# A two-layer graph network: GpSimd's indirect transfers without staging copies

## What was changed

GpSimd's programs in the three stages are written out instead of looped, so that every address is a constant. The scatters of the placing read the record buffer itself, with no copy into `rec_out`, and their indices lie in a buffer for all 98 groups. ScalarE writes the destination, as an integer, into a free column of the record; the gathers of scoring and of the edge stage take their offsets from that column of the sorted records, with no copies on GpSimd and no index operation on VectorE. The semaphores of these copies and turns go.

```diff
-C_ATTR, C_DST, C_SL, C_ID = 8, 10, 11, 12
+C_ATTR, C_DST, C_SL, C_ID, C_ROW = 8, 10, 11, 12, 13
@@ load_edges
-            pool.memset(e.rec[:, :, C_ID + 1:R], 0.0).then_inc(s_rcopy, 1)
+            pool.memset(e.rec[:, :, C_ROW + 1:R], 0.0).then_inc(s_rcopy, 1)
             act.activation(e.rec[:, :, C_DST], e.ids["dst"][:, :], ACT.Copy).then_inc(s_rcopy, 1)
+            act.activation(e.rec[:, :, C_ROW].bitcast(I32), e.ids["dst"][:, :], ACT.Copy).then_inc(s_rcopy, 1)
@@ place_and_project
-        idx = sb("row_idx", [P, 2, PG], I32)
-        out = sb("rec_out", [P, 2, PG, R], F32)
+        idx = sb("row_idx", [P, IT, PG], I32)
-                    wait_count(dve, s_sent[b], 16 * PG * i)
-                    dve.scalar_tensor_tensor(out=idx[:, b, :], in0=chunk[:, :], scalar=-float(NT - 1), in1=line[:, :],
+                    dve.scalar_tensor_tensor(out=idx[:, bass.ds(g, 1), :].rearrange("p g k -> p (g k)"), in0=chunk[:, :], scalar=-float(NT - 1), in1=line[:, :],
                                              op0=ALU.mult, op1=ALU.add).then_inc(s_idx, 1)
-                def record(g, b, j):
-                    pool.tensor_copy(out[:, b, j, :], e.rec[:, bass.ds(g * PG + j, 1), :].rearrange("p t r -> p (t r)")
-                                     ).then_inc(s_rec, 1)
-
-                def send(i, b):
-                    g = 2 * i + b
-                    wait_count(pool, s_sent[b], 16 * PG * i)
-                    record(g, b, 0)
+                for g in range(IT):
                     pool.wait_ge(s_idx, g + 1)
                     for j in range(PG):
-                        if j + 1 < PG:
-                            record(g, b, j + 1)
-                        pool.wait_ge(s_rec, PG * g + j + 1)
-                        pool.sem_inc(s_turn, 1)
                         pool.indirect_dma_start(
-                            c.rec_rows, bass.IndirectOffsetOnAxis(ap=idx[:, b, j:j + 1], axis=0),
-                            out[:, b, j, :], None, bounds_check=SLOTS - 1, oob_is_err=False).then_inc(s_sent[b], 16)
-                each_pair(pool, send)
+                            c.rec_rows, bass.IndirectOffsetOnAxis(ap=idx[:, g, j:j + 1], axis=0),
+                            e.rec[:, g * PG + j, :], None, bounds_check=SLOTS - 1, oob_is_err=False
+                        ).then_inc(s_sent[g % 2], 16)
@@
+def destination_rows(c, t):
+
+    return c.rec[:, t, C_ROW:C_ROW + 1].bitcast(I32)
@@ score
-        idx = sb("sc_idx", [P, RING, SG, R], I32)
-                def index(g, r, k):
-                    if k == 0:
-                        wait_count(pool, s_k[r], (g - r) * (16 * SG // RING))
-                    pool.tensor_copy(idx[:, r, k, :], c.rec[:, bass.ds(g * SG + k, 1), :].rearrange("p t r -> p (t r)")
-                                     ).then_inc(s_idx, 1)
-
-                def gather(g, r):
+                for g in range(NS):
+                    r = g % RING
                     wait_count(pool, s_prod, g - RING + 1)
                     for k in range(SG):
-                        ahead, slot, there = (g, r, True) if k + 1 < SG else group_at(g, r, 1, NS)
-                        if there:
-                            index(ahead, slot, (k + 1) % SG)
-                        pool.wait_ge(s_idx, SG * g + k + 1)
-                        pool.sem_inc(s_turn, 1)
                         pool.indirect_dma_start(kg[:, r, k * F:(k + 1) * F], None, c.k_dram[:, :],
-                                                bass.IndirectOffsetOnAxis(ap=idx[:, r, k, C_DST:C_DST + 1], axis=0)
+                                                bass.IndirectOffsetOnAxis(ap=destination_rows(c, g * SG + k), axis=0)
                                                 ).then_inc(s_k[r], 16)
@@ edges
-        idx = sb("ed_idx", [P, RING, G], I32)
-                def gather(g, r):
-                    pool.wait_ge(s_idx, g + 1)
+                for g in range(NG):
+                    r = g % RING
                     wait_count(pool, s_z, g - RING + 1)
-                    pool.sem_inc(s_turn, 1)
                     for k in range(G):
                         pool.indirect_dma_start(bg[:, r, k * F:(k + 1) * F], None, c.b_dram[:, :],
-                                                bass.IndirectOffsetOnAxis(ap=idx[:, r, k:k + 1], axis=0)
+                                                bass.IndirectOffsetOnAxis(ap=destination_rows(c, g * G + k), axis=0)
                                                 ).then_inc(s_b[r], 16)
-                each_group(pool, gather)
-                def index(g, r):
-                    wait_count(dve, s_b[r], (g - r) * (16 * G // RING))
-                    dve.tensor_copy(idx[:, r, :], c.rec[:, bass.ds(g * G, G), C_DST]).then_inc(s_idx, 1)
-                    for by, work in ((3, index), (2, front), (0, by_edges), (-3, back)):
+                    for by, work in ((2, front), (0, by_edges), (-3, back)):
```

More of the change, by code:

```diff
@@ L368, in place_and_project @@
     names = ("place_onehot_n place_onehot_w place_turned place_onehot_t place_gram place_earlier place_table_kept "
-             "place_counted place_slots masked slot slot_int slot_tile slot_scaled slot_lane slot_chunk slot_line row_index rec_slot")
+             "place_counted place_slots masked slot slot_int slot_tile slot_scaled slot_lane slot_chunk slot_line row_index")
     (s_ohl, s_ohw, s_tr, s_lt, s_gram, s_gm, s_tab, s_hist, s_slots, s_msk, s_red, s_int, s_tile, s_mul, s_lane, s_chunk,
-     s_line, s_idx, s_rec) = semaphores(nc, c.sems, names)
+     s_line, s_idx) = semaphores(nc, c.sems, names)
     s_sent = semaphores(nc, c.stack, "records_sent0 records_sent1")
-    (s_turn,) = semaphores(nc, c.sems, "scatter_turn")
     (s_x, s_kout, s_w, s_bias, s_parts, s_mm, s_qv, s_k) = semaphores(
@@ L744, in score @@
     nc = c.nc
-    names = ("sc_onehot_t sc_q sc_index sc_prod sc_dot sc_score sc_line sc_kept sc_ids sc_ids_t "
+    names = ("sc_onehot_t sc_q sc_prod sc_dot sc_score sc_line sc_kept sc_ids sc_ids_t "
              "sc_ids_kept sc_ids_shift sc_steps")
-    (s_oht, s_q, s_idx, s_prod, s_dot, s_sc, s_line, s_kept, s_ids, s_idt, s_idk, s_shift,
+    (s_oht, s_q, s_prod, s_dot, s_sc, s_line, s_kept, s_ids, s_idt, s_idk, s_shift,
      s_steps) = semaphores(nc, c.sems, names)
@@ L750, in score @@
     s_k = semaphores(nc, c.stack, "sc_k_in0 sc_k_in1 sc_k_in2 sc_k_in3")
-    s_turn, s_init = semaphores(nc, c.sems, "sc_gather_turn sc_init")
+    (s_init,) = semaphores(nc, c.sems, "sc_init")
     s_fid, s_new, s_pen, s_own, s_trail, s_lead = semaphores(
@@ L784, in _ @@
                 pool.memset(c.trail[:, :, :], -BIG).then_inc(s_init, 1)
-                def index(g, r, k):
-                    if k == 0:
-                        wait_count(pool, s_k[r], (g - r) * (16 * SG // RING))
-                    pool.tensor_copy(idx[:, r, k, :], c.rec[:, bass.ds(g * SG + k, 1), :].rearrange("p t r -> p (t r)")
-                                     ).then_inc(s_idx, 1)
-                def gather(g, r):
+                for g in range(NS):
+                    r = g % RING
                     wait_count(pool, s_prod, g - RING + 1)
                     for k in range(SG):
-                        ahead, slot, there = (g, r, True) if k + 1 < SG else group_at(g, r, 1, NS)
-                        if there:
-                            index(ahead, slot, (k + 1) % SG)
-                        pool.wait_ge(s_idx, SG * g + k + 1)
-                        pool.sem_inc(s_turn, 1)
                         pool.indirect_dma_start(kg[:, r, k * F:(k + 1) * F], None, c.k_dram[:, :],
-                                                bass.IndirectOffsetOnAxis(ap=idx[:, r, k, C_DST:C_DST + 1], axis=0)
+                                                bass.IndirectOffsetOnAxis(ap=destination_rows(c, g * SG + k), axis=0)
                                                 ).then_inc(s_k[r], 16)
-                index(0, 0, 0)
-                each_group(pool, gather, groups=NS)
             @block.vector
@@ L1632, in edges @@
     nc = c.nc
-    names = ("ed_weights ed_padded ed_onehot_f ed_turned ed_attr_t ed_onehot_t ed_index ed_attr ed_z ed_h "
+    names = ("ed_weights ed_padded ed_onehot_f ed_turned ed_attr_t ed_onehot_t ed_attr ed_z ed_h "
              "ed_o ed_f ed_sums ed_added ed_bias")
-    (s_w, s_pad, s_ohf, s_tr, s_att, s_oht, s_idx, s_at, s_z, s_h, s_o, s_f, s_sum,
+    (s_w, s_pad, s_ohf, s_tr, s_att, s_oht, s_at, s_z, s_h, s_o, s_f, s_sum,
      s_add, s_bias) = semaphores(nc, c.sems, names)
@@ L1638, in edges @@
     s_b = semaphores(nc, c.stack, "ed_b_in0 ed_b_in1 ed_b_in2 ed_b_in3")
-    s_turn, s_ones = semaphores(nc, c.sems, "ed_gather_turn ed_ones_set")
+    (s_ones,) = semaphores(nc, c.sems, "ed_ones_set")
     K = 9 * 2 * G
@@ L1744, in _ @@
                                              in1=b2k[:, :], op0=ALU.mult, op1=ALU.add).then_inc(s_bias, 1)
-                each_group(dve, step, lead=3, lag=3, rings=2)
```

(1 more changed line is left out.)

## The computation

```python
# layer 0
q, k, v = ((node_features @ W.T + b).reshape(N, H, D) for each of q, k, v)   # H = 8, D = 16
scores = jnp.sum(q[src] * k[dest], axis=-1) / jnp.sqrt(jnp.float32(D)) + attention_mask
seg_max = jax.ops.segment_max(scores, src, num_segments=N)
ex = jnp.exp(scores - seg_max[src])
weights = ex / jax.ops.segment_sum(ex, src, num_segments=N)[src]
out = jax.ops.segment_sum(v[src] * weights[:, :, None], dest, num_segments=N)
out = out.reshape(N, F) @ Wo.T + bo
x = _layernorm(x + out)
# layer 1
row, col = (edge_idx[0], edge_idx[1])
edge_in = jnp.concatenate([x[row], x[col], edge_features], axis=-1)
h = jax.nn.silu(edge_in @ eW1 + eb1)
edge_feat = jax.nn.silu(h @ eW2 + eb2)
agg = jax.ops.segment_sum(edge_feat, row, num_segments=x.shape[0])
out = jax.nn.silu(jnp.concatenate([x, agg], axis=-1) @ nW1 + nb1) @ nW2 + nb2
x = _layernorm(x + out)
```

## Where the time went without the edit

| | us |
|---|---|
| median of 3 runs | 5489.91 (5485.45 to 5490.59) |
| span of the profiled execution | 5485.4 |
| GpSimd (POOL) busy | 4120.0 (75%) |
| TensorE busy | 2866.4 (52%) |
| VectorE busy | 2423.9 (44%) |
| ScalarE busy | 779.2 (14%) |
| placing, first scatter's start to the last one's end | about 1,168 |
| scoring, in the same way | about 1,156 |
| edge stage, in the same way | about 1,063 |

### Its profile

How to read it: one execution, slowest core, us unless ns; L and a number is a source line. 1 busy time by engine, 2 the same in 40 slices (tenths; PEclk the granted TensorE clock), 3 DMA queues, 4 the chain that set the end, 5 groups by cost and what they waited for, 6 DMA issues and landing times. The chain is left out here.

```text
span 5485.4 us, 85482 instructions
## 1 busy us (share of the span) xinstructions
PE 2866.4 (52%) x21791; PEld 2562.0 (47%) x21792; DVE 2423.9 (44%) x6521; ACT 779.2 (14%) x1649; POOL 4120.0 (75%) x5002
## 2 busy tenths in 40 slices
PE   6444444442333333331565666666653577778776
PEld 5333333331333333331455555555553466677765
DVE  7655555552333333336533333333333644444445
ACT  0111111110000000000111111111111322222222
POOL 1688888886888888883588888888886377777773
PEclk9666666665555555555787778787786799999999
DMA  2300000001222222220243444444445433333333
GB/s 85 110 11 11 10 11 11 11 10 68 72 72 71 69 72 70 70 71 21 24 35 35 35 35 35 35 35 35 35 35 94 120 78 77 77 78 76 78 76 82
DMA packets 301449, 293.46 MB, mean 53 GB/s; under 512 B 62976, under 2 KB 240570, under 8 KB 300377
## 3 DMA queue, kind: packets, MB, share of 16 engines
q0 software_dynamic: 201376, 176.66, 20.7%
q1 hardware_dynamic: 100024, 116.22, 7.2%
HBM read 198.74 MB, written 93.92 MB: 53 GB/s over the span
## 5 line engine op out<-in xcount | busy, mean ns | idle before, releaser
L1106 POOL DMA_INDIRECT sums_dram<-we_merged_rows,we_idx x832 | 1289.7, 1550 | 385.3 <-issue 204.6
L1685 POOL DMA_INDIRECT ed_bg<-b_rows_dram,ed_idx x832 | 808.7, 972 | 262.5 <-issue 240.7
L800 POOL DMA_INDIRECT sc_k<-k_rows_dram,sc_idx x832 | 827.1, 994 | 145.3 <-POOL sc_idx L789 130.4
L640 POOL DMA_INDIRECT records_dram<-rec_out,row_idx x784 | 779.2, 994 | 207.9 <-POOL rec_out L627 164.4
L900 PE MATMUL ps_q<-tab,sc_oht 128*128 x1664 | 386.5, 426 | 740.8 <-DVE sc_oht L813 740.8
L900 PEld LDWEIGHTS ps_q<-tab,sc_oht 128*128 128x128 f32 x1664 | 358.8, 327 | 772.3 <-issue 772.3
L1257 PE MATMUL ps_merged<-we_rows,we_same_dst 128*128 128x129 f32 x1664 | 337.7, 366 | 585.2 <-issue 428.9
L1257 PEld LDWEIGHTS ps_merged<-we_rows,we_same_dst 128*128 128x128 f32 x1664 | 288.9, 261 | 620.9 <-issue 611.4
L1159 DVE SCALAR_TENSOR_TENSOR we_firsts<-we_merged_rows,lane_unmark,two_marks 128x4 f32<-128x4 f32 x208 | 46.3, 222 | 1012.6 <-ACT we_merged_rows L1202 1012.6
L828 DVE TENSOR_TENSOR sc_prods<-ps_q,sc_k 128x1024 f32<-128x1024 f32 x104 | 127.3, 1224 | 745.3 <-DMA sc_k<-k_rows_dram,sc_idx 745.3
L1719 DVE TENSOR_TENSOR vals<-vals,ps_ed_s 128x128 f32 x832 | 238.9, 287 | 391.8 <-PE ps_ed_s L1816 296.7
(11 more groups left out here) (307 smaller groups left out, 6534.6 us busy)
## 6 DMA issues: line engine op xcount, KB each, us to landing
sc_lane_rows<-lanes_dram SPq DMA_DIRECT2D x104, 256.0 KB, 3.4
ed_lane_rows<-lanes_dram SPq DMA_DIRECT2D x104, 256.0 KB
sc_k<-k_rows_dram,sc_idx POOLq DMA_INDIRECT x832, 2.5
sums_dram<-we_merged_rows,we_idx POOLq DMA_INDIRECT x832, 3.3
ed_bg<-b_rows_dram,ed_idx POOLq DMA_INDIRECT x832
sums_dram<-zero_rows SPq DMA_DIRECT2D x20, 640.0 KB, 8.7
records_dram<-rec_out,row_idx POOLq DMA_INDIRECT x784
mi_rows<-sums_dram SPq DMA_DIRECT2D x48, 256.0 KB, 4.5
```

The costliest lines, as they stand in the source:

```text
L640: pool.indirect_dma_start(c.rec_rows, bass.IndirectOffsetOnAxis(ap=idx[:, b, j:j + 1], axis=0), out[:, b, j, :], None, bounds_check=SLOTS ...
L800: pool.indirect_dma_start(kg[:, r, k * F:(k + 1) * F], None, c.k_dram[:, :], bass.IndirectOffsetOnAxis(ap=idx[:, r, k, C_DST:C_DST + 1], a ...
L1106: pool.indirect_dma_start(c.acc_dram[k][:, :], bass.IndirectOffsetOnAxis(ap=idx[:, r, k:k + 1], axis=0), rows[:, r, k, 0:F], None, compute ...
L1685: pool.indirect_dma_start(bg[:, r, k * F:(k + 1) * F], None, c.b_dram[:, :], bass.IndirectOffsetOnAxis(ap=idx[:, r, k:k + 1], axis=0)).the ...
```

## A guess before measuring

GpSimd was taken to bound the three changed stages. Savings of 153 us in placing, 79 in scoring and 10 in edges made about 240 us, so 5,250 us, range 5,190 to 5,310 us.

## On the chip

Change in run time: -3.3%.

| | us |
|---|---|
| before, median of 4 runs | 5487.68 (5484.93 to 5490.59) |
| changed, median of 4 runs | 5306.35 (5302.63 to 5314.7) |
| ratio to before | 0.9669, 95% interval 0.9656 to 0.9683 |
| profiled span, before and changed | 5485.4 and 5313.0 |
| GpSimd busy, before and changed | 4120.0 and 3802.2 |

The profiled execution of the changed kernel was the slowest of its four, 5314.7 us, so the spans differ by 172.4 us where the medians differ by 181.3.

A forecast was written before the change was run, and what follows sets the result against it.

The forecast's parts named there:

- The bound: Placing and scoring: GpSimd stays the bound; VectorE needs 629 and 409 us of work, TensorE less than 480 and 410 us.
- The gap of 0.30 us that a copy hides in: Between indirect transfers: a 0.30 us gap stays without the copy, so removal saves little more than 0.1 us inside a group.
- Placing, 153 us foreseen: Placing's 784 scatters: 0.994 us each plus a 0.30 us gap, 1,015 us in all, 153 us less.
- I keep the mean durations of the rows: All three stages: transfers keep their earlier mean times, 0.994 us in placing and 0.972 us in the edge stage.
- Scoring, 79 us foreseen: Scoring's 832 gathers: 1.294 us each with the gap, 1,077 us in all, 79 us less.
- Edges, 10 us foreseen: Edge stage's 832 gathers: 1,058 us, 5 us less, and perhaps 5 of the 9 us the first gather waits for its index.
- The way to a slower kernel: 2,448 written-out transfers: each waits 0.30 us for its code, 734 us more, 5,984 us; slower given chance 0.05.
- the boundaries: Between groups of placing and scoring: removing the copy also saves the boundaries; placing averages 1.490 us per record, 1.345 inside a group.

## Review

### Why the prediction was right, and which of its terms were off

The main cause of the 181 us (5487.68 to 5306.35 us) is that GpSimd, the bound of placing and scoring, no longer copies a record ahead of each of 1,616 indirect transfers. With such copies put back that nothing waits for, the kernel took 5432.32 us against 5481.28 before, 126 us above the change. The remaining 49 us go in the main to waits that went with the copies: in the placing a wait of 0.69 us at each of the 97 boundaries of groups, 67 us, part of which was lost again to collisions with VectorE. That the programs are written out brought nothing by itself: with that alone the kernel took 5490.05 us against 5490.9.

**The bound.** The prediction said that GpSimd stays the bound of placing and scoring. It does: after the change it is busy for 828 of 1,079 us and 807 of 1,061 us, and each idle gap but a few is one of about 0.30 us between two transfers.

**The gap of 0.30 us that a copy hides in.** The prediction held that taking out a copy of 0.21 us saves little more than 0.1 us, since a gap of 0.30 us takes its place, read from the edge stage, which had no copies. The gap came as foreseen, and the saving is 0.07 us: without copies a scatter beside an idle VectorE has a period of 0.97 + 0.30 = 1.27 us, with one of 0.97 + 0.21 + 0.16 = 1.34 us, even where the transfer doesn't wait for the copy.

**Placing, 153 us foreseen, 89 us measured.** This is the step that failed: "I keep the mean durations of the rows", 0.994 us for a scatter. It measured 1.056 us, which is 784 x 0.062 = 49 us; the mean gap was 0.32 us where 0.30 us had been taken, mostly by eight longer waits of 1.2 to 3.8 us, which is 15 us more. A scatter that starts while VectorE runs an operation with two inputs in SBUF is lengthened (a collision): after the change 250 scatters by 66 us together, before it 45 by 14 us. While VectorE works a scatter takes 1.105 us, afterwards 0.972 us. The low mean of before had two causes, and the change took away both.

The copies had taken a good part of the collisions, 22 us of 36 us. With copies back that nothing waits for, and VectorE running free, scatters lost 24 us and the copies 35 us, and the mean scatter was 1.006 us. The other cause was VectorE's wait for earlier scatters before it wrote indices. With that wait gone VectorE works through its 616 us in the first 703 us of the stage and meets more transfers. With the wait alone put back, scatters lost 48 instead of 66 us, the placing took 1061.5 instead of 1077.4 us and the kernel 5286.89 us, against 5490.9 before in that session. The wait's going thus added 18 of the 52 us by which the loss on scatters grew, about a third; the rest came with the copies' going. How many operations meet a transfer depends on the phase in which the two engines fall into step, and nothing in the rows of before gives that.

**Scoring, 79 us foreseen, 94 us measured.** Here the error of the same step had the other sign. A gather went from 0.994 to 0.970 us, 832 x 0.024 = 20 us, with 0.305 us between them. With the copies put back it took 0.996 us, so here the mean was the copies' doing as well.

**Edges, 10 us foreseen, a loss of 8 us measured** (7 us earlier at the start, 14.5 us longer). Again the mean duration was kept, 0.972 us, and measured 0.989 us. It is not the column of the record from which the offsets come: with VectorE's index operation put back, unread, the stage took 1059.6 us, and offsets came from the record still. With it, collisions cost the gathers 21 us instead of 38 us, most of them with VectorE's one-hot, which reads two SBUF tiles. The likely reason, not tried by itself, is that the operation waits for gathers to complete and so keeps the one-hot in step with them.

**Written-out code.** The way to a slower kernel, a wait for code at each transfer, did not come about: between the 832 gathers of scoring the gaps are 0.30 us, the longest 0.31 us.

The sum, 240 us foreseen and 181 us measured, is too large by the placing's scatters and the edge stage's, less what scoring gave. The likeliest time of 5,250 us is 56 us too low. The measured 5,306 us lies only 4 us inside the range of 5,190 to 5,310 us, and one of the four executions, at 5314.7 us, lies outside. The bound, the gap and the boundaries were foreseen rightly, but that the range held the time was partly luck: the misses of placing (64 us) and edges (18 us) were made smaller by scoring's 15 us the other way and by the median, 8 us below the profiled execution.

### What to carry to other kernels

Price the removal of a small operation on a bounding engine by a stage that lacks it, not by its own duration: here 0.21 us of copy was worth 0.07 us. A mean duration of GpSimd's indirect transfers belongs to the pace of VectorE beside them and to what else GpSimd does: a small operation between the transfers can take their collisions. When such an operation, or a wait that keeps the two engines in step, is removed, price the transfers between the shortest duration (all clear) and that plus VectorE's colliding operations, and look at where these fall: here those with two SBUF inputs, and in scoring also one that reads a tile and a column. A wait off the critical path can be worth keeping for that reason.

### What the runs showed of the hardware

**What a collision costs.** In the placing after the change, VectorE's operation on the table parts (L458), running at a scatter's start, lengthened 85 scatters by 0.37 to 0.38 us each. The lane one-hot (L223) lengthened 39 by 0.51 to 0.52 us and forty others by 0.06 to 0.09 us, as only its end reached into them. One of these operations that started 0.2 us or more after the transfer's start cost it nothing. VectorE's 832 additions in the edge stage (L1691), which read one input from PSUM, left the gathers that met no other operation at their usual time within 0.02 us. So whatever the two engines contend for, the transfer needs it only at its start. That it is the reading of the offsets fits all these rows and was not tried by itself.

Two tiles as inputs are not a condition. In scoring the one-hot that reads a bf16 tile and a column of partition numbers (L792) lengthened 40 gathers, by up to 0.53 us:

```profile
1487.61 0.74 DVE L792 TENSOR_SCALAR sc_oht<-sc_lane_rows,partition_number 128x1024 f32<-128x1024 bf16 x1
1487.74 1.42 POOL L781 DMA_INDIRECT sc_k<-k_rows_dram,records  x1 [0.30 <-issue]
```

**A long memset beside a gather.** The change lets the edge stage's gathers start before VectorE has cleared its sums. The timeline of the changed kernel, VectorE's memset and GpSimd's rows:

```profile
4160.62 1.03 POOL L1662 DMA_INDIRECT ed_bg<-b_rows_dram,records  x1
4161.15 5.29 DVE L1699 MEMSET vals<- 128x6272 f32 x1 [8.46 <-issue]
4161.96 0.97 POOL L1662 DMA_INDIRECT ed_bg<-b_rows_dram,records  x1 [0.30 <-issue]
4163.24 4.09 POOL L1662 DMA_INDIRECT ed_bg<-b_rows_dram,records  x1 [0.31 <-issue]
4167.64 0.94 POOL L1662 DMA_INDIRECT ed_bg<-b_rows_dram,records  x1 [0.30 <-issue]
```

One gather took 4.09 us instead of 0.94 us and ended 0.89 us after the memset; the one before it, wholly inside the memset, took 0.97 us. In each of the three variants of the change it was the fourth gather, of 2.84 or 2.85 us, and it too ended 0.89 us after the memset. Why the gathers ahead of it passed stays open. The Trainium skill, SBUF — State Buffer (SBUF: two separate sides, on the "DVE blocks DMA" trap), says that while VectorE runs in a mode that takes two ports, GpSimd is locked out of writing descriptors; the third gather looks like that, the second does not. Whether this memset runs in such a mode, no run here shows.

**Regular long gaps.** Scoring before had eight gaps of 1.8 us, about 133 us apart, in loop and in written-out form alike, and none in the four kernels whose transfers do not wait for a copy. The placing has such gaps, 1.1 to 2.3 us and some 145 to 170 us apart, in all six. Their cause is open.
